# Gram matmuls placed between the matmuls of the table lookups and of the first layer

## What was changed

The 128 matmuls of a gram block are cut into equal parts (`gram_part`), one behind each matmul of a lookup half (8 parts of 16) or behind each of the four contraction steps of a slice of layer 1 (4 parts of 32). The waits of the block (`gram_waits`) come before the lookup half or the slice. `looked_up` and `h1_done` are signalled by the last wide matmul, before the last part of the grams. In the lookup stage the grams go with the first two halves, in the other with slices 1 and 2 of layer 1 instead of 0 and 1, and ScalarE's copies follow. Blocks with no such partner stay whole: those of the first tile and those from `look_up_phase(LAST)` on. The instructions are otherwise the same.

```diff
--- before.py
+++ after.py
@@ -327,7 +327,10 @@
         @block.tensor
         def _(pe):
 
-            def look_up(q, n, half, first=False):
+            def look_up(q, n, half, first=False, gram=None):
+
+                if gram is not None:
+                    gram_waits(*gram)
                 if first and half == 0:
                     pe.wait_ge(low_cast, n + 1)
                 pe.wait_ge(onehot_built, 2 * (NL * q + n) + half + 1)
@@ -339,7 +342,10 @@
                         mm = pe.matmul(looked_ps[n % 2][:], parts[0:VROWS, n, part, HALF_CHUNKS * half + c, :],
                                        onehot[built(q, n, half) % BUILT][0:VROWS, c, 0:WIDE], start=(half == 0 and c == 0 and part == 0),
                                        stop=(half == 1 and c == HALF_CHUNKS - 1 and part == PARTS - 1))
-                mm.then_inc(looked_up, 1)
+                        if (c, part) == (HALF_CHUNKS - 1, PARTS - 1):
+                            mm.then_inc(looked_up, 1)
+                        if gram is not None:
+                            gram_part(*gram, PARTS * c + part, HALF_CHUNKS * PARTS)
 
 
             def turn(i, p, g, first=False):
@@ -353,28 +359,33 @@
 
 
 
-            def grams(i, p, h, first=False):
+            def gram_waits(i, p, h, first=False):
                 pe.wait_ge(group_placed, NG * (2 * i + p + 1))
                 pe.wait_ge(bottom_placed, i + 1)
                 pe.wait_ge(lookup_placed, NPLACES * (i + 1))
                 if not first:
                     pe.wait_ge(gram_moved, HALVES * (2 * i + p - 1) + h + 1)
-                for q in range(PER_QUAD):
+
+            def gram_part(i, p, h, part, of):
+
+                n = PER_QUAD // of
+                for q in range(n * part, n * part + n):
                     for c in range(NQUAD):
                         e = embT[:, P * p + (h * NQUAD + c) * PER_QUAD + q, :]
                         mm = pe.matmul(gram_ps[h][QUAD * c:QUAD * c + F, q, :], e, e, start=True, stop=True)
-                mm.then_inc(gram_done, 1)
-
-
+                if part == of - 1:
+                    mm.then_inc(gram_done, 1)
+
+            def grams(i, p, h, first=False):
+                gram_waits(i, p, h, first)
+                gram_part(i, p, h, 0, 1)
 
             def look_up_phase(i, q=None, k=None):
                 halves = halves_of(k) if q is not None else []
                 for m in range(max(len(halves), NG)):
-                    if k == 0 and m < HALVES:
-                        grams(i - 1, 1, m)
                     if m < len(halves):
-                        look_up(q, *halves[m])
-                    if k != 0 and m < HALVES:
+                        look_up(q, *halves[m], gram=(i - 1, 1, m) if m < HALVES else None)
+                    elif m < HALVES:
                         grams(i - 1, 1, m)
                     if m < NG:
                         turn(i, 0, m)
@@ -392,15 +403,19 @@
                         pe.wait_ge(y_ready, j)
                     if m >= 2:
                         pe.wait_ge(h1_ready, M1 * j + m - 1)
+                    gram = (grams_of, 0, m - 1) if grams_of is not None and 1 <= m <= HALVES else None
+                    if gram is not None:
+                        gram_waits(*gram)
                     for k, n in enumerate(chunk_rows):
                         tiles = slice(0, 2) if tile is None else slice(tile, tile + 1)
                         x = z[b][0:n, tiles, k, :] if k < CHUNKS else bottom[b][:].rearrange(
                             "d (t s) -> d t s", t=2)[:, tiles, :]
                         mm = pe.matmul(mlp_ps[m % 2][:, 0:width], w1[0:n, k, P * m:P * m + P], x,
                                        start=(k == 0), stop=(k == CHUNKS))
-                    mm.then_inc(h1_done, 1)
-                    if grams_of is not None and m < HALVES:
-                        grams(grams_of, 0, m)
+                        if k == CHUNKS:
+                            mm.then_inc(h1_done, 1)
+                        if gram is not None:
+                            gram_part(*gram, k, CHUNKS + 1)
                     if turn_of is not None:
                         turn(turn_of, 1, m)
                 for m in range(M2):
@@ -591,8 +606,8 @@
                         act.wait_ge(h2_done, M2 * j)
                     act.activation(h1[:, m, 0:width], mlp_ps[m % 2][:, 0:width], ACT.Relu,
                                    bias=bias1[:, m:m + 1]).then_inc(h1_ready, 1)
-                    if grams_of is not None and m < HALVES:
-                        move_gram(grams_of, 0, m)
+                    if grams_of is not None and 1 <= m <= HALVES:
+                        move_gram(grams_of, 0, m - 1)
                 for m in range(M2):
                     act.wait_ge(h2_done, M2 * j + m + 1)
                     if m == 0 and not first:
```

## The program it belongs to

```python
e = stack([tbl_f[ids[:, f]] for f in range(26)], axis=1)      # 2048 x 26 x 128
all_emb = concatenate([bottom_output[:, None, :], e], axis=1) # 2048 x 27 x 128
gram = einsum('bfd,bgd->bfg', all_emb, all_emb)               # 27 x 27 a sample
z = gram[:, TRIU_I, TRIU_J]                                   # 351 pairs
h = concatenate([z, bottom_output], axis=1)                   # 2048 x 479
h = maximum(h @ W_top1 + b_top1, 0)                           # 479 x 512
h = maximum(h @ W_top2 + b_top2, 0)                           # 512 x 256
y = h @ W_top3                                                # 256 x 1
```

## The kernel as it stood

| | |
|---|---|
| median of three runs | 410.21 us |
| profiled execution: its own time | 410.32 us |
| profiled execution: span | 408.5 us |
| TensorE matmuls, busy | 332.2 us (81%) |
| TensorE weight loads, busy | 261.6 us (64%) |
| VectorE, busy | 250.4 us (61%) |
| ScalarE, busy | 158.4 us (39%) |
| GpSimd, busy | 263.9 us (65%) |
| mean granted clock of TensorE | 0.966 |

### Its profile

The page is one execution under the profiler, slowest core; times in us unless marked ns, Lnnn a source line. Parts: engine busy times, 40 slices in busy tenths (PEclk is TensorE's granted clock), DMA queues, the critical chain, the costliest instruction groups (busy, mean ns, idle before and its releaser), DMA issues.

```text
span 408.5 us, 12635 instructions
## 1 busy us (share of the span) xinstructions
PE 332.2 (81%) x5412; PEld 261.6 (64%) x5412; DVE 250.4 (61%) x406; ACT 158.4 (39%) x285; POOL 263.9 (65%) x283
## 2 busy tenths in 40 slices
PE   0386668659789998899799998979699989938977
PEld 0264446447568676678578776867477867737876
DVE  1798989905967486558948494738937691230220
ACT  2233353225415262436233453346042435272433
POOL 5777777775744777777766777777747777770010
PEclk9999998968999999999999999999999999986989
DMA  5576565531531244233442253224422353320000
GB/s 138 173 188 178 180 187 131 126 94 55 146 75 51 81 104 111 78 81 83 119 99 64 69 131 97 76 71 122 103 67 78 85 126 80 85 66 17 19 21 3
DMA packets 34062, 39.42 MB, mean 96 GB/s; under 512 B 9526, under 2 KB 28043, under 8 KB 34009
## 3 DMA queue, kind: packets, MB, share of 16 engines
q0 software_dynamic: 8800, 17.89, 17.0%
q10 hardware_dynamic: 15638, 11.02, 11.3%
q1 hardware_dynamic: 9571, 9.72, 8.0%
HBM read 35.50 MB, written 0.01 MB: 87 GB/s over the span
## 4 chain that ended last, share of the span: by engine, by line
PE 51%; DVE 30%; issue 9%; DMA 4%; ACT 4%; SPq 2%; DVEq 0%
DVE onehot L463 25%; PE mlp_ps L399 14%; PE gram_ps L365 12%; PE looked_ps L339 11%; PE mlp_ps L411 7%; PE turned L351 5%; DMA ids_wide<-ids_looked 4%; DVE parts L481 2%; DVE embT L223 2%; ACT gram L213 2%; PE mlp_ps L419 2%; ACT embT L554 2%; SPq L277 1%; DMA z<-gram 0%; ACT h L600 0%
## 5 line engine op out<-in xcount | busy, mean ns | idle before, releaser
L309 POOL DMA_INDIRECT rows<-tbl,ids_now x272 | 260.2, 957 | 104.1 <-issue 73.5
L463 DVE TENSOR_SCALAR onehot<-ids_wide,row_number 128x513 fp32r<-128x513 int32 x288 | 193.3, 736 | 15.2 <-DMA ids_wide<-ids_looked 15.2
L339 PE MATMUL looked_ps<-onehot,parts 125*128 125x512 f32 x576 | 158.2, 419 | 47.1 <-DVE parts L481 27.4
L339 PEld LDWEIGHTS looked_ps<-onehot,parts 125*128 125x128 f32 x576 | 107.2, 196 | 82.4 <-DVE onehot L463 29.6
L223 DVE COPY embT<-turned 128x256 f32<-128x256 f32 (+1 forms) x84 | 48.4, 584 | 121.6 <-PE turned L351 121.5
L213 ACT COPY gram<-gram_ps 27x432 f32<-27x432 f32 x124 | 63.4, 511 | 64.9 <-PE gram_ps L365 55.9
L365 PE MATMUL gram_ps<-embT 128*27 128x27 f32 x4096 | 55.3, 197 | 23.6 <-issue 16.9
L365 PEld LDWEIGHTS gram_ps<-embT 128*27 128x27 f32 x4096 | 46.8, 108 | 37.3 <-issue 34.9
L399 PE MATMUL mlp_ps<-z,w 126*128 126x256 f32 (+1 forms) x216 | 49.8, 369 | 0.4 <-ACT y L605 0.4
L351 PE MATMUL turned<-identity,rows 128*128 128x128 f32 x272 | 45.6, 277 | 3.1 <-issue 1.7
L351 PEld LDWEIGHTS turned<-identity,rows 128*128 128x128 f32 x272 | 33.8, 141 | 12.4 <-issue 3.7
(11 more groups left out here) (22 smaller groups left out, 59.3 us busy)
## 6 DMA issues: line engine op xcount, KB each, us to landing
ids_wide<-ids_looked ACTq DMA_DIRECT2D x36, 256.5 KB, 5.0
rows<-tbl,ids_now POOLq DMA_INDIRECT x272, 3.3
gram<-tbl SPq DMA_DIRECT2D x4, 500.0 KB
embT<-tbl SPq DMA_DIRECT2D x3, 500.0 KB
bottom<-bottomT SPq DMA_DIRECT2D x8, 128.0 KB
gram<-tbl ACTq DMA_DIRECT2D x2, 500.0 KB
ids_wide<-ids_looked SPq DMA_DIRECT2D x3, 256.5 KB, 11.5
z<-gram SPq DMA_DIRECT2D x16, 39.0 KB
```

Of the source, the lines that this page charges most:

```text
L309: pool.indirect_dma_start(rows[p][:, GATHERED.index(f), :], None, tables[f - 1], bass.IndirectOffsetOnAxis(ap=ids_now[:, slot, f - 1:f], a ...
L339: mm = pe.matmul(looked_ps[n % 2][:], parts[0:VROWS, n, part, HALF_CHUNKS * half + c, :], onehot[built(q, n, half) % BUILT][0:VROWS, c, 0: ...
L463: ins = dve.tensor_scalar(onehot[h % BUILT][:, c, :], ids_wide[:, n % WIDE_SLOTS, :, 0:RUN], row_number[:, k:k + 1], None, ALU.is_equal)
```

## Measured

Run time went up by 6.0%.

The kernel became slower: 435.27 us (median of four runs, 433.98 to 437.2) against 411.2 us for the kernel before in the same comparison, a ratio of 1.0599 with a 95% interval of 1.0527 to 1.0671. The profiled execution has a span of 432.1 us, against 408.5 us. Some executions of any kernel run longer at a lower granted clock; the ratios here leave them out.

The account below looks back on a forecast made before the run. The prediction took the kernel to be bound by TensorE, and in turn by VectorE, where the change acts. Closed holes gain 13 us, turns cost 8 us: a net gain of 5 us, to 405 us, range 396 to 415.

Parts of the forecast that it names:

- the price of a turn: Lookups to grams on TensorE: each change from wide to narrow matmuls costs up to 0.12 us, 8 to 10 us on the path.
- The count of 120 turns: Added changes to grams: 7 more in each of 12 lookup blocks, 3 more in each of 12 layer blocks.
- the strongest way to the other side: Returns to wide matmuls expose weight loads, 0.2 us a round trip, instruction holes move elsewhere: about 418 us; slower 0.22.
- the gain: Instruction holes in 24 mixed gram blocks close, 2.33 to 1.53 us each: 19 us on TensorE, 13 us on the path.
- the share that lies on the path: Gram time on TensorE: two thirds (49 of 74.6 us) counts on the chain that ended last.
- the layer's copies only shift within slack: Layer grams one slice later: this only shifts ScalarE copies that have slack; no cost was counted.

## Looking back

### Why the prediction was wrong

It forecast 405 us, a gain of 5; the kernel took 435.27 us, a loss of 24.

The main cause is the turn between wide matmuls over TensorE's whole array and narrow ones in a column quarter of it. A Gram matmul uses one column quarter, a lookup or layer matmul the whole array. After each wide matmul the weight load of the first narrow one isn't loaded ahead: it starts 0.43 us after the wide one's start, where the next wide weight load comes after 0.22 us. Together with the way back a turn costs 0.28 us in the lookups (a pitch of 0.67 us, less 0.217 us for the wide matmul and 0.175 us for 16 grams) and 0.20 us in the layer. The change adds 84 turns of the first sort and 36 of the second: 23.5 and 7.2 us on TensorE at full clock, as an estimate from these pitches. With two parts instead of eight in the lookups, 72 turns fewer, the ratio to the kernel before fell from 1.0599 to 1.0145; with short matmuls over the whole array the same mixing left the weight loads without a stop, and a lookup half with its Gram matmuls took 5.46 us both mixed and in blocks. These short matmuls had 128 weight columns instead of 27, so that it is the form and not the narrow weights was not shown apart. The Trainium skill, page "TensorEngine Tiling (Array Packing)", section "Key Properties", says that a change of the tiling mode, as opposed to another tile of the same mode, drains TensorE. The runs agree with this: the stops stand where the form changes, and among the 16 grams, which go from quarter to quarter, nothing stops.

The first step that failed is the price of a turn, "up to 0.12 us". It was read from two starts of matmuls, of a gram and of a transpose behind eight lookups: 2.07 against 1.95 us. That shows only that the gram starts later than a transpose, whose early start overlaps the lookups, and not the way back. A warning stood on another row: in the timeline of the weight loads of the kernel before, the gram blocks looked at have 0.33 to 0.36 us idle ahead of them, put down to "issue", and a transpose behind lookups has none. The count of 120 turns was right, and the strongest way to the other side named the right mechanism with 0.2 us a turn, but gave it only 418 us, 8 us of loss for 24 us on TensorE, and too little weight.

The second is the gain. The forecast took the average of all 32 gram blocks above 1.53 us, 0.80 us, for holes that close, and counted it for the 24 blocks that are mixed: 19 us on TensorE, 13 us on the path. But of the 16.9 us of "issue" idle time ahead of Gram matmuls in the kernel before, 10.1 us lay in the eight blocks that stay whole (4.42 us in the first tile, 1.59, 1.86 and 2.19 us near the end), and only 6.8 us in the 24. The mixed blocks of the kernel after have none left, and the 7.5 us that remain all lie in whole blocks. So the mechanism was right, holes close under mixing, and the size was about a third of what was forecast. Part of it shows in the layer: 36 turns of 0.20 us are 7.2 us, and with the grams mixed into the layer alone the kernel lost only some 3.3 us.

The third is the share that lies on the path, two thirds for costs as for gains. In the lookup stage that took 22.70 us before, no hole was there to close and no ids came late after; 14 more turns, 3.9 us on TensorE, made it 3.5 us longer. The mixing stands at the head of the stage, where VectorE waits for the transposes behind each half (121.5 us in all before, 140.2 us after), so little of what TensorE loses is made up later in the stage.

Missed altogether was the chain behind the grams. With two lookup halves of 5.33 us instead of 3.8 and 3.9 us, ScalarE's Gram copies, and behind them the transfer of ids that it starts, came late: VectorE waited 3.15 us for ids, TensorE 3.98 us for VectorE, and then the granted clock was 0.70 for the next 5.76 us. When that one transfer was started before the second Gram copy, two stages were 3.2 and 2.7 us shorter, their clock stayed at 1.00, and the kernel took 429.13 us. That is 5.9 of the 24 us at most, since in the later of the two stages the kernel before had a shorter wait of the same kind. The forecast said that the layer's copies only shift within slack and looked at no others; in the layer that held as far as its small loss shows, in the lookups the copies had no slack.

### What to carry to other kernels

Count how often TensorE changes between matmuls over the whole array and matmuls in column quarters, and look for its cost in the idle time ahead of the weight loads and in the pitch of the whole sequence, not in the starts of single matmuls. Before counting on holes to close, add them up over the blocks that the change touches, not over all. Keep quarter-sized matmuls together in blocks; to relieve the instruction supply, two long parts are much cheaper than eight short ones (418.1 against 435.27 us), and here neither gained anything over one block. When work is put ahead of a lookup half, follow what the copying engine does behind it as far as the transfers it starts.

### What the runs showed of the hardware

The weight load of a narrow matmul in a column quarter waits for the wide whole-array matmul ahead of it: it came 0.43 us after that one's start instead of 0.22 us, and the round trip cost 0.28 us with 512 moving columns and 0.20 us with 256. Where all matmuls used the whole array, 27-column ones alternated with 512-column ones at no cost (5.46 us for a lookup half either way). Short matmuls over the whole array took 0.109 us each with 27 moving columns (a block of 32 took 3.49 us at a clock of 1.00); transposes with 128 moving columns took about the same (three of them put the next lookup off by 0.25 us, four by 0.36 us, so one more by 0.11 us). It isn't the moving columns that set the pace there. TensorE's granted clock was 0.70 in the 5.76 us after one idle time of 3.98 us, that is, partly at 1.2 instead of 2.4 GHz; it stayed at 1.00 in the same stage when the longest idle time was 0.89 us, and in the kernel before in a stage with one of 1.89 us. At the lower level a lookup with its 16 grams took 1.06 us instead of 0.67 us.
